# Graph-attention layer: keys masked during the ScalarE evacuation, values projected token-first, scores on half rows, loop written out; norm factors spread by transposes

## The diff under test

In the norm, the product with the scaled identity is replaced by four transposes of a broadcast column. In the graph layer, ACT writes the keys of each half row (64 features, 4 heads) already masked, by a scale and a bias that are zero outside the head, into blocks kept for a whole group. Values are projected with the tokens as the stationary side, so that they come out token-first, 32 token rows for each of two directions and two head parities; ACT copies them into blocks whose zeros are set once. Scores lie as head, direction, 32 columns of which 20 are used, so that one transpose takes two heads with both directions, and one product sums both directions. Score products use 64 rows of the array. PSUM tiles are split 2, 2, 2, 2 in place of 2, 3, 1, 2. The loop over groups is written out. The value blocks lie where layer 3's first feed-forward weights go, so those are loaded at the start of layer 3.

```diff
-    def vector_diagonal(self, v, n, w):
-
-        v.wait_ge(self.inverted.sem, self.inverted.after(n))
-        shape = [P, self.CHUNKS, P]
-        self.nc.vector.tensor_tensor(self.sum[:].rearrange("p (c t) -> p c t", t=P), self.K["ident"].unsqueeze(1).broadcast_to(shape),
-                                     self.inv[:].unsqueeze(2).broadcast_to(shape), ALU.mult).then_inc(self.diagonal.sem, 1)
-
     def tensor_spread(self, pe, n, w):
 
-        pe.wait_ge(self.diagonal.sem, self.diagonal.after(n))
-        self.nc.tensor.matmul(self.ps, self.K["ones"][:], self.sum[:], start=True, stop=True).then_inc(self.spread.sem, 1)
+        pe.wait_ge(self.inverted.sem, self.inverted.after(n))
+        for c in range(self.CHUNKS):
+            column = self.inv[:, c:c + 1].broadcast_to([P, P])
+            last = self.nc.tensor.transpose(self.ps[:, c * P:(c + 1) * P], column, self.K["ident"])
+        last.then_inc(self.spread.sem, 1)
...
-        kt = m.sb("l2_k", [P, 2, DIRS * KT, GB * NGT])
-        vt = m.sb("l2_v", [P, 2, DIRS * KT, GB * NGT])
-        key_blocks = m.sb("l2_key_blocks", [P, 2, 2, DIRS * KT, KC])
-        value_cols = m.sb("l2_value_columns", [P, 2, DIRS * KT, KC])
-        value_blocks = m.sb("l2_value_blocks", [P, 4, NC, CH * DH])
-        sc = m.sb("l2_scores", [P, 2, DIRS, H * NGT])
-        pt = m.sb("l2_probs_t", [P, DIRS, NC, P])
+        key_blocks = m.sb("l2_key_blocks", [P, 2, DIRS * KT, GB, HR, NGT])
+        value_blocks = K["arena_first"].rearrange("p (u b h n) -> p u b h n", u=2, b=GB, h=HP)
+        sc = m.sb("l2_scores", [P, 2, H, DIRS, PAD])
+        pt = m.sb("l2_probs_t", [P, HP, P])
...
-            with engine.Fori(1, NG - 2, 2) as i:
-                slots(i, i + 1, 1)
-                slots(i + 1, i + 2, 0)
+            for i in range(1, NG - 1):
+                slots(i, i + 1, i % 2)
...
-                    else:
+                    elif kind == "k":
                         for t in range(KT):
                             dst = ps[:, t * GB * NGT:(t + 1) * GB * NGT]
                             for k in range(KT):
-                                last = nc.tensor.matmul(dst, w_at("l2_w" + kind, d, k)[:, t * P:(t + 1) * P], first_tokens(sfk[:, k]), start=(k == 0), stop=(k == KT - 1))
+                                last = nc.tensor.matmul(dst, w_at("l2_wk", d, k)[:, t * P:(t + 1) * P], first_tokens(sfk[:, k]), start=(k == 0), stop=(k == KT - 1))
+                    else:
+
+                        for b in range(NP):
+                            at = (d * NP + b) * S
+                            for k in range(KT):
+                                for r in range(P // PAD):
+                                    last = nc.tensor.matmul(ps[r * PAD:(r + 1) * PAD, b * P:(b + 1) * P], sfk[:, k, at:at + PAD],
+                                                            K["l2_wv"][:, k, r * P:(r + 1) * P], start=(k == 0), stop=(k == KT - 1))
                     last.then_inc(g_fm.sem, 1)
 
             def scores(n, u, p):
-                pe.wait_ge(g_kb.sem, g_kb.after(n, p))
                 pe.wait_ge(g_fe.sem, g_fe.after(n, 5))
                 g_a0.wait(pe, n, p - 1)
                 for d in range(DIRS):
+                    for t in range(KT):
+                        for r in range(2):
+                            rows = slice(r * ROWS, (r + 1) * ROWS)
+                            for b in range(2):
+                                tok = (2 * p + b) * S
+                                dst = ps_s[b * S:(b + 1) * S, r].rearrange("p (h d m) -> p h d m", d=DIRS, m=PAD)[:, t * HR:(t + 1) * HR, d, 0:NGT]
+                                last = nc.tensor.matmul(dst, q[rows, u, d * KT + t, tok:tok + S], key_blocks[rows, u, d * KT + t, 2 * p + b],
+                                                        start=True, stop=True)
+                last.then_inc(g_s.sem, 1)
+
+            def probs_t(n, p):
+
+                pe.wait_ge(g_pn.sem, g_pn.after(n, p))
+                for half in range(2):
+                    g_pt.wait(pe, n, 2 * (p - 1) + half)
+                    for i in range(HP // 2):
+                        at = (half * HP // 2 + i) * 2
+                        last = nc.tensor.transpose(ps_r[:, half, i * P:(i + 1) * P], sc[:, p % 2, at:at + 2].rearrange("p h d m -> p (h d m)"), K["ident"])
+                    last.then_inc(g_t.sem, 1)
+
+            def attend(n, p, u):
+                pe.wait_ge(g_fe.sem, g_fe.after(n, 6 + p // 2))
+                pe.wait_ge(g_pt.sem, g_pt.after(n, 2 * p + 1))
+                g_or.wait(pe, n, p - 2)
+                for t in range(KT):
                     for b in range(2):
-                        for t in range(KT):
-                            tok = (2 * p + b) * S
-                            last = nc.tensor.matmul(ps_s[b * S:(b + 1) * S, d, t * KC:(t + 1) * KC], q[:, u, d * KT + t, tok:tok + S],
-                                                    key_blocks[:, p % 2, b, d * KT + t], start=True, stop=True)
-                last.then_inc(g_s.sem, 1)
-
-            def probs_t(n, p):
-
-                pe.wait_ge(g_pn.sem, g_pn.after(n, p))
-                for d in range(DIRS):
-                    g_vb.wait(pe, n, 4 * (p - 1) + 1 + d)
-                    for i in range(NC):
-                        last = nc.tensor.transpose(ps_r[0:R, d, i * P:(i + 1) * P], sc[:, p % 2, d, i * R:(i + 1) * R], K["ident"])
-                    last.then_inc(g_t.sem, 1)
-
-            def values_t(n, p, i):
-
-                b, d = i // 2, i % 2
-                if i == 0:
-                    pe.wait_ge(g_vc.sem, g_vc.after(n, p))
-                    g_vb.wait(pe, n, 4 * (p - 1) + 3)
-                elif i == 3:
-                    pe.wait_ge(g_vb.sem, g_vb.after(n, 4 * p))
-                else:
-                    g_pt.wait(pe, n, 2 * p + i - 1)
-                for c in range(NC):
-                    a = value_cols[:, b, d * KT + c // 2, (c % 2) * R:(c % 2 + 1) * R]
-                    last = nc.tensor.transpose(ps_r[0:R, (i + 2) % 3, c * P:(c + 1) * P], a, K["ident"])
-                last.then_inc(g_v.sem, 1)
-
-            def attend(n, p):
-                pe.wait_ge(g_vb.sem, g_vb.after(n, 4 * p + 3))
-                pe.wait_ge(g_pt.sem, g_pt.after(n, 2 * p + 1))
-                g_or.wait(pe, n, p - 1)
-                for b in range(2):
-                    for c in range(NC):
-                        for d in range(DIRS):
-                            half = (c % 2) * CH * DH
-                            last = nc.tensor.matmul(ps_o[half:half + CH * DH, 0, c // 2 * P + b * S:c // 2 * P + (b + 1) * S], value_blocks[0:R, 2 * b + d, c],
-                                                    pt[0:R, d, c, b * S:(b + 1) * S], start=(d == 0), stop=(d == DIRS - 1))
+                        for c in range(HP // KT):
+                            chunk = (c // 2) * 2 * KT + t * 2 + c % 2
+                            last = nc.tensor.matmul(ps_o[c * 2 * DH:(c + 1) * 2 * DH, p % 2, t * P + b * S:t * P + (b + 1) * S],
+                                                    value_blocks[:, u, 2 * p + b, t * HP // KT + c], pt[:, chunk, b * S:(b + 1) * S], start=True, stop=True)
                 last.then_inc(g_o.sem, 1)
...
-                            g_kb.wait(act, n, -NP - 1)
+                            g_s.wait(act, n, -NP - 1)
                         for t in range(KT):
                             j = d * KT + t
-                            last = nc.scalar.activation(kt[:, w, j], ps[:, t * GB * NGT:(t + 1) * GB * NGT], ACT.Identity,
-                                                        bias=kb[:, j:j + 1], scale=1.0 / np.sqrt(DH))
+                            src = ps[:, t * GB * NGT:(t + 1) * GB * NGT].rearrange("p (b m) -> p b m", m=NGT)
+                            for h in range(HR):
+                                last = nc.scalar.activation(key_blocks[:, w, j, :, h], src, ACT.Identity, bias=kbm[:, j, h:h + 1], scale=ks[:, h:h + 1])
                     else:
                         if d == 0:
-                            g_vc.wait(act, n, -NP - 1)
-                        last = nc.scalar.copy(vt[:, w, d * KT:(d + 1) * KT].rearrange("p a n -> p (a n)"), ps[:, 0:KT * GB * NGT])
+                            g_o.wait(act, n, -NP - 1)
+                        for e in range(2):
+                            rows = slice(e * ROWS, (e + 1) * ROWS)
+                            src = ps[rows].rearrange("p (b h n) -> p b h n", b=NP, n=DH)
+                            last = nc.scalar.copy(value_blocks[rows, w, d * NP:(d + 1) * NP, :, e * DH:(e + 1) * DH], src)
                     last.then_inc(g_fe.sem, 1)
...
-            def value_rows(n, p):
-
-                for i in range(4):
-                    act.wait_ge(g_v.sem, g_v.after(n, 4 * p + i))
-                    a = ps_r[0:R, (i + 2) % 3].rearrange("p (t a n) -> p t a n", t=KT, a=4)[:, :, 0:4:3]
```

(93 more changed lines are left out.)

45 lines of the change are left out of this document (24 added, 21 removed).

## The computation

```python
# graph layer; B=128, N=64, F=256, H=16 heads of dh=16, the first 20 tokens are keys, two directions d
def _gat_attention(self_feat, cond_adj, label_bias, Wq, bq, Wk, bk, Wout, bout):
    kv = self_feat[:, :ng]
    qh = (self_feat @ Wq.T + bq).reshape(B, N, H, dh)
    kh = (kv @ Wk.T + bk).reshape(B, ng, H, dh)
    aff = jnp.einsum('bnhd,bmhd->bnhm', qh, kh) * (1.0 / np.sqrt(dh))
    aff = jnp.where(cond_adj[:, :, None, :] > 0, aff, NEG) + label_bias[:, :, None, :]
    w = jax.nn.softmax(aff, axis=-1)
    out_t = jnp.einsum('bnhm,bmf->bnhf', w, kv)
    return (jnp.einsum('bnhf,hgf->bnhg', out_t, Wout) + bout.reshape(H, F // H)).reshape(B, N, F)
output = self_feat + sum over d of _gat_attention(self_feat, ..., Wq[d], ...)
x = x + relu(output)

# norms of the other layers: a factor rsqrt(mean(x * x) + eps) for each token, times x
```

## Baseline

| what | value |
|---|---|
| median of 3 runs | 3477.52 us (3474.01 to 3478.68) |
| the profiled execution's own time, and its span | 3478.36 us, 3476.2 us |
| granted clock of TensorE, mean | 0.958 |
| PE busy | 3164.0 us (91%) |
| DVE busy | 2152.4 us (62%) |
| ACT busy | 1358.2 us (39%) |
| POOL busy | 1556.8 us (45%) |
| graph layer: the copy of self features with the output bias (line 1423, two in each group), first and last start | 1484.0 us, 2138.6 us |
| norm spreads (line 440), first and last start | 69.1 us, 3424.2 us |

### Profiler output for the unedited kernel

The page is one execution under the profiler, slowest core; times in us unless marked ns, Lnnn a source line. Parts: engine busy times, 40 slices in busy tenths (PEclk is TensorE's granted clock), DMA queues, the critical chain, the costliest instruction groups (busy, mean ns, idle before and its releaser), DMA issues. The chain is left out here.

```text
span 3476.2 us, 47071 instructions
## 1 busy us (share of the span) xinstructions
PE 3164.0 (91%) x17528; PEld 2043.5 (59%) x17528; DVE 2152.4 (62%) x2522; ACT 1358.2 (39%) x1977; POOL 1556.8 (45%) x1067
## 2 busy tenths in 40 slices
PE   4899999968999999989999998699999999999998
PEld 3466666646777777666666666444454444444444
DVE  5677777634555555388888888455555555555552
ACT  1233333324444444344444444233334443333342
POOL 1455555424333333377877778333333332333330
PEclk7999999979999999999999999699999999999999
DMA  5000000010000000010000000000000000000000
GB/s 199 3 0 0 0 0 0 0 46 1 0 0 0 0 0 0 25 56 22 21 21 21 21 21 11 1 1 13 7 6 6 6 6 6 6 12 6 6 7 13
DMA packets 17177, 49.44 MB, mean 14 GB/s; under 512 B 1488, under 2 KB 8016, under 8 KB 16848
## 3 DMA queue, kind: packets, MB, share of 16 engines
q1 hardware_dynamic: 17104, 48.45, 3.9%
HBM read 40.05 MB, written 8.39 MB: 14 GB/s over the span
## 5 line engine op out<-in xcount | busy, mean ns | idle before, releaser
L554 POOL TENSOR_TENSOR l_h_low<-l_h,l_h_high 128x512 fp32r<-128x512 f32 x256 | 384.7, 1510 | 349.3 <-ACT l_h_high L549 349.3
L1674 PE MATMUL l_psag<-l_m,weights_a 128*128 128x512 f32 x1024 | 482.4, 605 | 27.0 <-DVE l_m L451 27.0
L1674 PEld LDWEIGHTS l_psag<-l_m,weights_a 128*128 128x128 f32 x1024 | 187.1, 191 | 259.8 <-issue 248.2
L547 ACT ACTIVATE l_h<-l_psh,bias_columns 128x512 f32<-128x512 f32 x256 | 175.8, 687 | 334.1 <-PE l_psh L471 333.2
L1661 PE MATMUL l_pso<-l_h,l_fo 128*128 128x512 f32 x512 | 243.6, 598 | 0.0
L471 PE MATMUL l_pso<-l_h_high,l_w_high 128*128 128x512 f32 x512 | 240.2, 469 | 0.0
L1714 ACT ACTIVATE l_silu<-l_psag,bias_columns 128x512 f32<-128x512 f32 x128 | 87.7, 685 | 373.0 <-PE l_psag L1674 373.0
L1741 POOL TENSOR_TENSOR l_scores<-l_scores,l_sums 128x1024 f32<-128x1024 f32 x64 | 121.7, 1902 | 245.8 <-DVE l_sums L1756 245.8
L471 PE MATMUL l_psh<-l_m_high,l_w_high 128*128 128x512 f32 x512 | 216.0, 422 | 14.9 <-issue 8.9
L1335 POOL TENSOR_TENSOR l_key_blocks<-l_k,constants 128x640 f32<-128x640 f32 x128 | 218.0, 1723 | 0.0
L1807 DVE SCALAR_TENSOR_TENSOR l_h<-l_psag,bias_columns,l_silu 128x512 f32<-128x512 f32 x128 | 96.0, 750 | 187.8 <-PE l_psag L1674 187.8
(11 more groups left out here) (307 smaller groups left out, 7125.1 us busy)
## 6 DMA issues: line engine op xcount, KB each, us to landing
l_adj<-in_adj SPq DMA_DIRECT2D x16, 880.0 KB, 4.5
x_all<-in_x SPq DMA_DIRECT2D x16, 512.0 KB, 3.6
out_x<-x_all SPq DMA_DIRECT2D x16, 512.0 KB, 2.6
weights_a<-in_L_cond_W SPq DMA_DIRECT2D x2, 1024.0 KB, 17.3
l_w<-in_L_cond_mlp_w SPq DMA_DIRECT2D x2, 1024.0 KB, 7.6
weights_a<-in_L_cond_w_fc SPq DMA_DIRECT2D x1, 2048.0 KB, 10.0
x_all<-in_L_cond_Wm SPq DMA_DIRECT2D x1, 1536.0 KB, 7.3
x_all<-in_L_cond_film_w SPq DMA_DIRECT2D x2, 512.0 KB, 9.2
```

The costliest lines, as they stand in the source:

```text
L547: self.nc.scalar.activation(self.h[:, b], self.ps_h[:, j % 2], self.func, bias=self.b1[:, j:j + 1]).then_inc(self.act.sem, 1)
L554: self.nc.gpsimd.tensor_tensor(self.h_low[:, b], self.h[:, b], self.h_high[:, b], ALU.subtract).then_inc(self.low.sem, 1)
L1674: last = nc.tensor.matmul(ps_ag[:, part], w_fc[:, k, c:c + P], min_[:, u, k], start=(k == 0), stop=(k == KT - 1))
```

## Forecast, written ahead of the run

The prediction took TensorE's pace to bound the graph layer. From 3477.5 us it took 120 (graph layer) and 60 (norms) and added 5 (clearing buffers), about 3300 us, 8 in 10 between 3250 and 3360.

## Timing with the edit

Change in run time: -4.2%.

The kernel after takes 3331.13 us (3330.3 to 3334.25) against 3476.49 us (3474.01 to 3478.68) before: ratio 0.9584, 95% interval 0.9567 to 0.96. That is 145.4 us less, inside the stated range and 31 us above the stated 3300 us.

The account below looks back on a forecast made before the run.

Parts of the forecast that it names:

- What bounds the kernel before: Graph layer: runs at TensorE's pace, PE busy 40.83 us in a steady 45 us slice.
- The sizes of TensorE's new products: Graph layer: scores fall from 87.9 to about 55 us, attend from 86.9 to about 44, values' projection becomes 87.
- the four terms: Graph layer, PE's changes: masked-value transposes gone (125.9 us), scores and attend smaller, values' projection larger; net 9.6 us less a group.
- the stated way to slower: Graph layer: four-row-group value products don't overlap, 140 ns a record, 285 us instead of 37; with padded score tiles 3530 us.
- That this relief shortens the group: Graph layer: PE loses about 9.6 us a group and stops being the limit; 7.5 to 8 us off 15 groups.
- VectorE as the next limit, at 33 to 35 us busy: Graph layer: DVE limits next, falling from about 37 us a group to 33 to 35 us.
- A group at about 36 us: Graph layer: one group of tokens, about 43.6 us before, takes about 36 us after the change.
- Interference from GpSimd: Graph layer: DVE's 256-element update takes 1258 ns, apparently from a crowded POOL, which loses both masking products.
- The graph part, 115 to 120 us: Graph layer: 7.5 to 8 us off each of 15 groups, 115 to 120 us in all.
- Norms, 60 us: Norms: four transposes of about 123 ns save 62 us of PE, 31 us of idle goes; 60 of 93 us counted.
- Clearing the buffers, 5 us: Graph layer: clearing two buffers at the start costs about 5 us.
- Writing out the loop, "a little": Graph layer: writing the loop out adds a little to the 115 to 120 us gain.

## Afterwards

### Why the time fell by 145 us, and where the prediction was right and wrong

Two parts of the change add up to the 145.4 us. The norms' transposes alone, put into the kernel before, give 64.7 us; the graph layer's new code gives the other 80.7 us. The graph layer works through 16 groups of tokens, and in the steady ones a group fell from 43.84 to 37.53 us.

The main cause in the graph layer is that GpSimd was relieved of the masking products, not that TensorE was. With the kernel before as it was, and only those products cut to an eighth (seven of eight heads got zero keys and values), the time fell by 99.5 us (3478.26 to 3378.77 us) and a group from 43.84 to 37.26 us. That alone is more than the whole graph part. With the changed kernel, and about the same load given back to GpSimd as work that nobody uses, the time rose by 70.6 us (3331.1 to 3401.7 us), although TensorE's work per group stayed at 30 us. That is no faster than the norms and the written-out loop would be by themselves, if their gains add up (3479.0 - 64.7 - 18.3 = 3396.0 us), so TensorE's relief without GpSimd's gave next to nothing. The load given back waits for nothing, while the old one waited for keys and values, so where it meets VectorE isn't the same, and it also made TensorE wait 3.2 us a group for GpSimd's normalised scores; its 70.6 us are no exact share. The chain is this: while GpSimd works, the VectorE operations that meet it are held up; VectorE then gets late to the row sums of the next group (it adds two feature halves, and TensorE sums them over the partitions); TensorE, which runs in a fixed order, waits for them, and its products behind the wait take longer. In four groups of the kernel before TensorE waited 10.4 us for those sums and 5.5 us for GpSimd's own masked values.

- **What bounds the kernel before: wrong.** The prediction read 40.8 us of PE in 45 us as TensorE's pace. TensorE's own floor is 37.0 us a group, seen when GpSimd's masking products were cut (99% busy, granted clock 1.00). The rest was 4.0 us of waits for VectorE and GpSimd and 2.8 us of products stretched at the lower granted clock (0.93 in the mean; 0.50 for 5.4 us right behind the waits of one group, 1.00 from two microseconds later on). A busy share of 91% with a clock under 1.00 was no proof of the limit.
- **The sizes of TensorE's new products: near for scores and attend, too high for the values.** Forecast 55 and measured 51.2 us for the scores, 44 and 49.2 us for the attend products, 87 and 62.3 us for the values. The sum, 9.6 us less TensorE work a group, was met at 9.7 us partly by luck: the four terms give 10.9 us, and TensorE's other products took 1.2 us more, at a granted clock of 0.91 for 0.93. The four 32-column quarters do overlap, 30 ns a record of 128 columns, so the stated way to slower (140 ns a record) did not come about.
- **That this relief shortens the group: wrong as a cause.** With TensorE's relief the steady group is 37.53 us, no shorter than the 37.26 us without it and with GpSimd relieved. With the value products issued twice in the changed kernel, TensorE's work rose by 3.4 us a group and the whole time by 2.6 us, no more than the series of runs differ. The relief has a worth only once VectorE is shorter too: with GpSimd's once-a-group product of the adjacency cut short the group took 34.39 us, below TensorE's old floor of 37 us.
- **VectorE as the next limit, at 33 to 35 us busy: right**, 33.4 us. **A group at about 36 us: too short**, 37.53 us. The term left out is VectorE's idle time, 4.1 us a group, of which 2.0 us wait for an exponential and 1.3 us for self products. The exponential stands behind the key evacuations in ScalarE's order: these are even in sum, as forecast (19.5 and 19.6 us of ScalarE a group before and after), but they now come as one block of 6.1 us (from 1745.67 us on in one group), and the exponential starts at its end, at 1751.60 us. The 2.0 us are unchanged in the kernel with the shorter adjacency product, so they are a cost of their own.
- **Interference from GpSimd: right.** The 256-element update fell from 1258 to 425 ns and the copy with the output bias from 1499 to 480 ns. A part moved: the subtraction of the maximum takes 3.27 us once a group because it starts inside GpSimd's 4.20 us product of the adjacency and ends 0.7 us after it. Taking that collision out was worth 42.7 us. The Trainium skill, SBUF — State Buffer, section Who interferes with whom, says that a VectorE instruction with two SBUF inputs contends with a GpSimd instruction that reads SBUF, that one in a two-port mode contends with GpSimd too, and that whoever issues first gets the shared port pair for the whole instruction. The traces agree: operations with two SBUF inputs were held up, and so was the scalar operation from SBUF to SBUF (1499 for 480 ns; that it runs in a two-port mode is not shown). The reduction stayed at 820 ns whatever GpSimd did, and the operation that reads PSUM at 787 ns with GpSimd's load given back and without it.
- **The graph part, 115 to 120 us: mis-sized.** The norms alone give 64.7 us, so the graph part gives 145.4 - 64.7 = 80.7 us, the written-out loop included. About 37 us are missing. 23 of them are the steady group: it lost 6.3 us, 95 us over 15 groups, where 115 to 120 us were forecast. The other 14 us are lost at the start, since from the first to the last copy of self features with the output bias (two in each group) the time fell by 80.3 us and not by 95. The prediction took all 15 groups at the steady length, but in the kernel before the first two, between starts of GpSimd's product of the adjacency, were short, 34.3 and 40.4 us, and they now take 38.4 and 37.2 us: 0.9 us more together, where two steady groups lost 12.6. The first grew because VectorE's first operation on scores comes 15.4 us after that first copy in place of 10.8 us, behind the 6.1 us block of key evacuations and the larger value projection. The shorter end of the last group (35.4 for 45.2 us) and the costs at the head of the graph layer and in layer 3 (5.9 and 3.4 us) cancel.
- **Norms, 60 us: right**, 64.7 us with the norms alone. In layers 0 and 1 TensorE's time for the spreads fell from 73.6 to 41.3 us, and its waits ahead of them from 31.0 to 8.5 us. The four transposes take 161 ns each (41.3 us for 256), not 123 ns. **Clearing the buffers, 5 us: right in size**, 5.9 us at the head of the graph layer, of which 3.3 us are VectorE's wait for the clearing, and another 3.4 us in layer 3 from a cause not traced. **Writing out the loop, "a little": too small.** Put alone into the kernel before it gives 18.3 us.
- **The total came closer than its mechanism, by luck**, 3331 for 3300 us: the mistake about the limit left a group length that was near, since TensorE's floor (37.0 us) and VectorE's new pace (37.5 us) lie half a microsecond apart.

### What to carry to other kernels

The highest busy share doesn't show that TensorE is the limit while its granted clock is under 1.00 and its products stand behind waits; sum its work at full clock and compare with the stage's length. Look for VectorE operations whose mean is far above that of the same form elsewhere (1258 ns for 256 elements), find the GpSimd instruction that they meet, and try first to shorten or move that. Work moved to an engine with room costs where it stands in that engine's order, not in its sum: the key evacuations, one block of 6.1 us, held an exponential back and cost VectorE 2.0 us a group.

### What the runs showed of the hardware that was not expected

- GpSimd products that nothing waits for cost 70.6 us: 25 us more GpSimd work a group stretched VectorE's busy time by 6.2 us.
- A SBUF-to-SBUF scalar operation on VectorE over 512 elements takes 480 ns alone and 1495 ns beside GpSimd; a 640-element operation takes 0.82 us alone and up to 3.28 us.
- The loop over groups cost 18.3 us against the same code written out, 2.6 us for each of its seven passes. TensorE's idle time was 4.0 us a group either way; its products took 39.8 us at a granted clock of 0.93 with the loop and 38.7 us at 0.96 without it.
- A wait of TensorE costs more than its length. The kernel before idled 4.0 us a group ahead of products, and its granted clock was 0.93 in the mean. In one group it was 1.00 before the waits, 0.50 (1.2 GHz) for 5.4 us behind them and 1.00 (2.4 GHz) from two microseconds later on. Without these waits it stayed at 1.00, and the same products took 2.8 us less a group. One 512-column product takes 592 ns at the higher level and up to 1217 ns at the lower.
- Products of 64 rows and 64 columns or of 32 columns, in different parts of the array, run at 25 ns a record of 80 columns (51.2 us for 2048) and 30 ns a record of 128 columns (62.3 us for 2048), where full products take 147 ns for 160 columns (75.1 us for 512).
